# GpSimd's bias addition tied to the rows of its turn, and the first table cleared in nine transfers instead of 36

**Profile.** How to read it: one execution, slowest core, us unless ns; L and a number is a source line. 1 busy time by engine, 2 the same in 40 slices (tenths; PEclk the granted TensorE clock), 3 DMA queues, 4 the chain that set the end, 5 groups by cost and what they waited for, 6 DMA issues and landing times. The chain is left out here.

```text
span 4369.4 us, 74019 instructions
## 1 busy us (share of the span) xinstructions
PE 3141.5 (72%) x17579; PEld 2561.3 (59%) x17579; DVE 2946.5 (67%) x12628; ACT 2180.9 (50%) x4662; POOL 2808.4 (64%) x2332
## 2 busy tenths in 40 slices
PE   1433343336677687777999999979999477778799
PEld 1433333335566454444666666659999466666698
DVE  3666666658776999995555555546666577777477
ACT  1323222224443687774444444446666344444698
POOL 4777777768888653225777777723344588887443
PEclk9666666667655899998999999989999687877899
DMA  7444444457677785554667777768786133333686
GB/s 292 101 89 91 93 90 90 90 146 194 175 182 186 173 230 179 184 159 119 151 147 148 151 149 155 148 159 246 242 248 210 33 43 43 42 43 40 210 273 232
DMA packets 444649, 652.77 MB, mean 149 GB/s; under 512 B 76219, under 2 KB 229967, under 8 KB 444329
## 3 DMA queue, kind: packets, MB, share of 16 engines
q1 hardware_dynamic: 282344, 468.85, 33.1%
q0 software_dynamic: 156800, 154.58, 24.6%
q10 hardware_dynamic: 5184, 26.16, 1.5%
HBM read 364.71 MB, written 284.62 MB: 149 GB/s over the span
## 5 line engine op out<-in xcount | busy, mean ns | idle before, releaser
L743 POOL DMA_INDIRECT sums<-edges_total,edges_scatter_to x784 | 1259.1, 1606 | 351.5 <-issue 229.3
L155 DVE BATCH_NORM_STATS2 edges_stats<-edges_rows 128x6 f32<-128x128 f32 x980 | 214.7, 280 | 539.3 <-DMA edges_rows<-x,edges_index 243.0
L915 PE MATMUL edges_p_tail<-edges_msg,edges_equal 128*128 128x256 f32 (+1 forms) x1960 | 417.5, 382 | 102.1 <-ACT edges_msg L1908 67.2
L727 POOL DMA_INDIRECT edges_rows<-in_x,edges_index x392 | 375.0, 957 | 171.3 <-issue 113.4
L727 POOL DMA_INDIRECT edges_rows<-sums,edges_index x392 | 382.1, 975 | 155.8 <-issue 117.0
L915 PEld LDWEIGHTS edges_p_tail<-edges_msg,edges_equal 128*128 128x128 f32 x1960 | 368.1, 239 | 194.1 <-issue 93.1
L727 POOL DMA_INDIRECT edges_rows<-x,edges_index x392 | 379.4, 968 | 135.2 <-issue 117.7
L205 ACT ACTIVATE edges_rows<-edges_rows,edges_shift,edges_rstd 128x128 f32<-128x128 f32 x980 | 392.1, 480 | 147.6 <-DVE edges_shift L191 147.6
L1043 PE MATMUL edges_p_turned<-ident,edges_rows 128*128 128x128 f32 x196 | 54.5, 433 | 471.6 <-ACT edges_rows L205 471.6
L2221 POOL DMA_INDIRECT dst_rows_ahead<-sums,dst_index x196 | 185.9, 949 | 321.6 <-SPq L2206 255.7
L1043 PEld LDWEIGHTS edges_p_turned<-ident,edges_rows 128*128 128x128 f32 x196 | 34.9, 216 | 480.9 <-ACT edges_rows L205 389.6
(11 more groups left out here) (302 smaller groups left out, 8597.3 us busy)
## 6 DMA issues: line engine op xcount, KB each, us to landing
sums<-zeros SPq DMA_DIRECT2D x192, 264.0 KB
nodes_t<-sums SPq DMA_DIRECT2D x98, 512.0 KB, 3.7
sums<-zeros ACTq DMA_DIRECT2D x36, 709.5 KB, 13.6
sums<-zeros SPq DMA_DIRECT2D x192, 133.0 KB
sums<-zeros SPq DMA_DIRECT2D x192, 132.0 KB
edges_t<-sums SPq DMA_DIRECT2D x98, 258.0 KB, 4.0
nodes_t<-sums SPq DMA_DIRECT2D x98, 258.0 KB, 2.9
edges_t<-sums SPq DMA_DIRECT2D x98, 256.0 KB, 3.0
```

The lines of the kernel that those rows point to most:

```text
L155: ins = dve.bn_stats(stats[:, k, :], x)
L727: pool.indirect_dma_start(rows[:, b, j, :], None, of[:, :], bass.IndirectOffsetOnAxis(ap=index[:, b, j:j + 1], axis=0)).then_inc(s.gathere ...
L743: pool.indirect_dma_start(table[:, :], bass.IndirectOffsetOnAxis(ap=s.to[:, at, j:j + 1], axis=0), s.total[:, at, j, :], None, compute_op= ...
L915: ins = pe.matmul(to(j), pairs(s.equal[:, b % 2, :], k)[:, j * P:(j + 1) * P], messages(k), start=(k == j), stop=(k == J - 1))
```

**Starting point.**

| what | value |
|---|---|
| time, median of 3 runs | 4370.34 us (4365.93 to 4374.83) |
| profiled execution: its time, its span | 4371.15 us, 4369.4 us |
| busy over the span | PE 3141.5, VectorE 2946.5, GpSimd 2808.4, ScalarE 2180.9 us |
| issues of the first zeros | 36 of 709.5 KB; 0.349 / 1.274 / 3.604 us each (min/median/max); median 13.6 us from issue to landing |
| DMA rate while they run | 407 to 418 GB/s; their queue moved 26.16 MB |
| first scatter-add of layer 0 (L743) | starts at 108.74 us |
| `base` by VectorE, 36 groups | 1457.3 to 1636.7 us (start to start) |
| `base` by GpSimd, 62 groups | 1648.0 to 1987.2 us; 1.265 / 1.552 / 2.225 us each |
| busy in 1660 to 1990 us (330 us) | PE 242.97, VectorE 304.10, ScalarE 249.87, GpSimd 90.73 us |

**Task.**

```python
def _layer1(node_feat, edge_feat, src, dst, ...):
    e = (edge_feat @ We1 + be1) @ We2 + be2
    msg = relu(e + node_feat[src])
    pooled = segment_sum(msg, dst)
    h = (1.0 + eps) * node_feat + pooled
    h = relu(bn(h @ Wm1 + bm1)) @ Wm2 + bm2
    return bn(h)
h = maximum(layernorm(x), 0.0)
x = x + layer0(h, ...)          # attention: exp weights, segment sums, elu
h = maximum(layernorm(x), 0.0)
x = x + _layer1(h, ...)
...
```

**Modification.** The number of groups whose bias VectorE adds goes from 36 to 40. For the others GpSimd waits until x1 of the group five further on is written (or of the last group), where it waited for the group's own x1; its wait for `finish` stays. The first table is cleared by nine transfers of 5,676 elements a partition instead of 36 of 1,419, from a buffer of their own; the zeros buffer used by later clearings shrinks to 528 elements a partition and is set behind the other.

```diff
-FIRST_CHUNKS = 36
+FIRST_CHUNKS = 9
...
-            g.zeros = early.enter_context(nc.sbuf_tensor("zeros", [P, zero_chunks(g.T[0], FIRST_CHUNKS)[1]], F32))
+            g.zeros = early.enter_context(nc.sbuf_tensor("zeros", [P, zero_chunks(g.T[2], CHUNKS)[1]], F32))
...
-def zero_first(act, g):
+def zero_first(act, g, zeros):
...
     for i in range(FIRST_CHUNKS):
-        act.dma_start(v[:, i * n:(i + 1) * n], g.zeros[:, 0:n]).then_inc(g.zeroed[0], 16)
+        act.dma_start(v[:, i * n:(i + 1) * n], zeros[:, 0:n]).then_inc(g.zeroed[0], 16)
...
+    q.zeros = sb("first_zeros", [P, zero_chunks(g.T[0], FIRST_CHUNKS)[1]])
...
-                zero_first(act, g)
+                zero_first(act, g, q.zeros)
...
-                dve.memset(g.zeros[:, :], 0.0).then_inc(zeros_set, 1)
+                dve.memset(q.zeros[:, :], 0.0).then_inc(zeros_set, 1)
+                dve.memset(g.zeros[:, :], 0.0)
...
-BIAS_ON_VECTOR = 36
+BIAS_ON_VECTOR = 40
...
                     pool.wait_ge(base_ready, BIAS_ON_VECTOR)
-                    pool.wait_ge(x1_ready, grp + 1)
+                    pool.wait_ge(x1_ready, min(grp + 6, NODE_GROUPS))
                     pool.wait_ge(out_ready, grp - RING + 1)
```

**Predicted.** The prediction took ScalarE's queue issuing zeros to hold the first stage, and VectorE, waiting for GpSimd, the node part of layer 1. Gains add: 26 + 41 + 2 = 69, so 4301 us, range 4270 to 4338.

**After the run.** Change in run time: -1.5%.

The changed kernel took 4306.34 us (median, 4303.92 to 4310.7) against 4371.91 us for the kernel before in the same runs: ratio 0.9853, 95% interval 0.9836 to 0.9870, so 65.6 us less. The span of the profiled execution is 4305.1 us.

A forecast was written before the change was run, and what follows sets the result against it.

The forecast's parts named there:

- The node part: Node part of layer 1: VectorE's mix waits 0.94 us a turn for GpSimd's addition; moving that addition saves 41 us.
- a quarter off: Node part of layer 1: every fourth turn two-operand work follows the statistics and still waits, so three quarters of 0.94 count.
- One argument: Node part of layer 1: GpSimd adds beside the statistics, which read one operand; only two-operand work every fourth turn waits.
- Four groups to VectorE: Node part of layer 1: four groups' bias moved to VectorE save about 0.4 us each, 2 us.
- The first stage: Clearing by nine transfers frees ScalarE's queue earlier; GpSimd then runs without gaps, so 26 us reach the end.
- The opening of the edge stage: Start of the edge stage: nine issues need 3 to 12 us, so it opens near 20, some 37 us earlier.
- The reason given: ScalarE's queue: issuing 36 transfers of zeros occupies it for 48.0 us, most of it waiting for the transfers.
- what the edge stage loses: Start of the edge stage: first gathers share DMA engines with zeros until about 75 us; of 37 us, 26 were taken.

**Why the prediction was nearly right in the sum, with a miss in each part.**

The main cause of the 65.6 us: GpSimd's bias addition no longer meets VectorE's mix. With GpSimd's wait alone changed, to the new rows of the group five further on, the kernel took 4319.09 us against 4368.97, 49.9 us less. The second cause, clearing the first table in nine transfers instead of 36, gave 11.8 us alone (4357.19 against 4368.97).

**The node part: mechanism right, size short.** The forecast said that the mix, 1.76 us beside GpSimd and 0.745 without, waits for GpSimd's addition, and that it would fall back. It did: mean 1689 to 745 ns. That the cost is a wait, and not bandwidth shared between the two, is what both sides point to. Before, GpSimd took 1.55 us when it started during VectorE's scaling, which reads two operands in SBUF and was itself not slowed (0.68 us), and the mix ended 0.55 us behind GpSimd; after, GpSimd takes 1.27 us and the mix 0.745. The Trainium skill, "SBUF — State Buffer", section "Who interferes with whom", says that VectorE and GpSimd share one pair of ports, that it is an exclusive lock, and that a VectorE instruction with two SBUF inputs contends with a GpSimd instruction that reads SBUF. The trace agrees, with these four numbers; but the mix ended 0.55 us behind GpSimd where it takes 0.745 alone, so some 0.2 us of it were not held up.

**The sizes there.** The forecast took 0.94 us for each of 58 groups, 54.5 us, and a quarter off, 41 us. The 49.9 us above are for 62 groups, for which the same rule gives 44. For 58 groups, putting GpSimd's old wait back into the changed kernel cost 49.3 us (4355.65 against 4306.34), 46.4 of them between VectorE's first addition and the last finish in the traces (536.5 against 490.1). In these two traces all mixes together are busy 126.6 and 73.0 us: 53.6 saved, where 54.5 was forecast. The short operations that follow the statistics in every fourth turn take 12.0 us back, where 13.6 was forecast. They do wait, but only for what is left of GpSimd's 1.27 us after 0.87 us of statistics: 0.46 us in the guard of the inverses, 0.32 in the first operation of the variances. The term that the forecast had at nothing is VectorE's idle time ahead of the finish, which fell from 25.2 to 22.1 us. Together 53.6 - 12.0 + 3.1 = 44.7 of the 46.4. The 3 us between the 46.4 of the traces and the 49.3 of the times are not explained, and are within what the runs differ by. The room was there: TensorE, busy 243 of 330 us before, is now busy 222 of 260.

**One argument was incomplete.** The forecast placed GpSimd beside the statistics because these read one operand, and expected only two-operand work to wait. The guard, a tensor_scalar on one operand in SBUF, waited too: 615 ns against 157. The finish, which reads PSUM and SBUF, was not slowed (687 ns). The same section of the Trainium skill says that copy, cast and tensor_scalar can enter a mode that takes both ports even with one input; the guard's 615 ns agree.

**Four groups to VectorE: 2 us forecast, nothing in the time of the kernel that can be told.** With GpSimd's old wait and nine transfers of zeros the kernel took 4355.65 us with 40 groups on VectorE, and 4357.19 with 36. The traces show the node part 4.9 us shorter with 40, and 1.8 shorter under the new wait. The forecast's reason, 0.4 us a group, makes up 1.7 of the 4.9. Under the new wait it would even count the other way, as a turn takes 5.13 us with VectorE adding and 4.72 with GpSimd. What the forecast did not look at is the handover: with 36 groups GpSimd comes late from its scatter-adds and one mix waits for it, 5.04 us with the old wait and 2.59 with the new, where with 40 none takes over 1.76 and 0.75.

**The first stage: 26 us forecast, 11.8 measured.** The opening of the edge stage was right: 19.0 us, forecast near 20, 38.3 us earlier than before. The reason given was only partly right. The issues were said to be mostly waits for the transfers, yet one issue took 1.271 us in the median with 2838 KB and 1.274 with 709.5 KB: the usual cost does not depend on the bytes. Little of the 48 us can have been such waiting: 36 issues at the median are 45.9 us, though some of the 36 took up to 3.604 us and none of the nine over 1.288.

**The step that failed there** was what the edge stage loses while zeros and gathers share the DMA engines: 11 us of 37 forecast, 25.6 of 38.3 found, as two gaps in GpSimd's row of 9.35 and 16.80 us. A gain of 26 us means a first scatter-add at 82.7 us, which is when the last zeros landed; it came at 96.0. The forecast had looked at the gathers and at the landing of the zeros, and not at the store that stands between a gather and its use. ScalarE norms a group in place only when its raw rows are saved, and the save of group 1 took 28.8 us beside the zeros, where no save had taken over 3.7. With the norm written to a buffer of its own, so that nothing waits for the save, the first scatter-add came at 83.2 us instead of 96.0 and the kernel took 4292.32 us instead of 4306.34. What is left of the loss is the slow landing of the gathered rows (a gap of 9.3 us) and of the zeros themselves (4.15 us, until 82.7). The Trainium skill, "DMA: Bandwidth & Descriptors", section "Queues, rings and completion order", says that each DMA engine takes turns between its queues, a whole packet at a time; that small transfers in another queue then crawl behind large ones agrees with 28.8 against 3.7 us. In the traces the packets of the zeros held 20.2 KB on average after the change and 5.0 before (26.16 MB in 1296 and in 5184 packets), those in the saves' queue 0.5 KB (4.35 MB in 8430). But no run varied the size of a packet by itself.

The two misses, 8 us too little in the node part (41 against 49.3 for the 58 groups) and 14 too much in the first stage, nearly cancel: 4301 us forecast, 4306.34 measured. That the sum came so close is luck.

**What to carry to other kernels.**

When GpSimd and VectorE work side by side, look for VectorE operations that are longer in one stretch than in another with the same shape, and place GpSimd's work, by its wait, beside operations that don't grow: changing the one wait of GpSimd's addition saved 50 us here without removing any work. When work moves from one engine to another in the middle of a stage, look at where the second engine is at that moment: here a mix waited 5 us because GpSimd came late and caught up in one piece. When a queue is freed early but the bytes stay, the time of issuing is gained at once and partly given back: list every transfer of the next stage on which work waits, stores too, and take its landing time under the load.

**What was not expected of the hardware.**

- A tensor_scalar of 16 elements a partition, one operand in SBUF, waits for a GpSimd addition like a two-operand operation (615 ns against 157), while the statistics of 128 elements (280 ns) and an addition of PSUM and SBUF (687 ns) run beside it at full pace.
- Issuing a transfer over 128 partitions in a row of such transfers took 1.27 us in the median, for 2838 KB as for 709.5 KB; the first took 0.35.
- A store of 256 KB took 28.8 us to land beside nine transfers of 2838 KB in another queue, against 3.7 at most before. In the kernel with 36 transfers of zeros the stores began when most of the zeros had landed, so the size of the single transfer was not told apart from the amount still under way.
